# The last half's sums y + down on VectorE for all four blocks, by pairs of batches, and the last ranks from these sums alone

## The chip, the cores and the metric

The kernel runs on one core of one Trainium2 chip. The metric is the device time of one execution in microseconds (us). It is measured from outside the program; the span of the profile, which runs from the first to the last recorded instruction, lies inside it.

## What is computed

The input x holds 8 batches of 128 tokens with 512 features, all in f32. Four layers are added to it in turn, each with a residual: x becomes x + layer(x). The output is the x after the fourth.

```
x = x + L0(x)   # x W0^T + gated low-rank experts, top 2 of 8
x = x + L1(x)   # x W1^T, W1 quantized by a codebook, plus a low-rank delta
x = x + L2(x)   # down(silu(gate(x)) * up(x)), 1376 wide, each of the three with adapters of rank 16
x = x + L3(x)   # Bx = x B[i]^T (rank 16), then Bx A[i]^T; the adapter i is chosen per batch
```

The change lies where layers 2 and 3 meet at the very end: with y the input of layer 2, the input of layer 3 is y + down, its ranks are (y + down) B[i]^T, and the result is (y + down) + ranks A[i]^T.

## The kernel before

**Layout.** Everything is kept with the features on the partitions. y is a tile of 128 partitions x 4 blocks x 1024 tokens (1024 = 8 batches of 128), where block c holds features 128c to 128c+127. The tokens are worked on in two halves of 512. `half(1)` is the second one, and within it p = 0 and p = 1 are its two pairs of batches, 256 tokens each. A matmul with full precision is made of three fp32r matmuls (`three`, L373 to L376) on operands that ScalarE and VectorE have split in a high and a low part.

**Order of the work.** Each engine has a program written out by hand, and semaphores tie them together. Layer 2 is the body: for each half, eleven tiles of 128 hidden features pass through gate, up and down (`gate`, `up`, `down`, L529 to L574). The down products of a half gather in the four PSUM banks DOWN to DOWN+3, one for each block of y. Everything of the first half (its down, its layer 3, its output) is done while TensorE works on the second half. What is left after the second half's last tile can lie beside nothing. It begins at L715, and the change is in this part.

**The end, as it was.**

1. `t_down` (L549) and `t_select` compute the ranks of the down adapter; ScalarE copies them to td (`stacked_ranks`, L867).
2. `down_lora(1)` (L576) adds the adapter to the four DOWN banks: two matmuls per block, and semaphore s_dn rises after each block.
3. The ranks of layer 3 are gathered in two banks, `ends` = SPARE for pair 0 and UP for pair 1. One call of `b3_pair` (L586) makes one block's contribution to one pair, four small f32 matmuls in four column strips of the array. There were twelve calls: four on y alone for blocks 1 and 3 (L719 to L721); and in `last_results` (L619) eight more, on the sum y + down for blocks 0 and 2, and on down alone for blocks 1 and 3. Since the ranks are linear, y and down can be multiplied apart and meet in PSUM.
4. For that, VectorE added down to y for blocks 0 and 2 as whole halves of 512 tokens (`with_down`, L1278 to L1284), waited until TensorE had read the old y of blocks 1 and 3 (s_yr, L1300), and then added down to these as well. ScalarE had copied down of blocks 1 and 3 to the tile dn (L939 to L941), which both TensorE and VectorE read.
5. Pair by pair VectorE scales and masks the ranks to tm (`last_scaled`, L1286), ScalarE rounds them to t_hi (L945), and VectorE makes td of both (`last_stacked`, L1292). The order on VectorE was scaled 0, scaled 1, stacked 0, stacked 1.
6. TensorE adds blocks 0 and 2 of the sum to the output banks with an identity (L634, four matmuls of 256 columns in f32) and then the product of td with A (L641, four fp32r matmuls for each pair). For both pairs the four L634 matmuls came ahead of all L641.
7. ScalarE copies blocks 0 and 2 of each pair from PSUM to y (L949), VectorE adds blocks 1 and 3 (L1311). Four transfers of 256 KB take the last half to DRAM: SyncE issues one for blocks 0 and 2 of pair 0 (L365) and one each for blocks 1 and 3 of the two pairs (L367), and ScalarE's queue the one for blocks 0 and 2 of pair 1 (L951). The program ends when all have landed (L368).

ScalarE works strictly in the order written: both roundings to t_hi, then the two copies of L949. The wait for GpSimd's last A stack (p_a3) stood behind the identity matmuls.

Of the kernel before, what the change touches and what calls it, by code (L numbers as in the profile page):

```python
# [17 lines left out]
ALU = mybir.AluOpType  # L18
# [7 lines left out]
P = 128  # L26
D = 512
KC = D // P
NB = 8
BT = 128  # L30
TOK = NB * BT
H = TOK // 2
# [15 lines left out]
GATE, UP, TDOWN, SPARE, DOWN = 0, 1, 2, 3, 4  # L48


def program(nc, t):
    with ExitStack() as ctx:
        cursor = [-(-nc.sbuf_base // 64) * 64]

        def sb(name, shape, dt=F32, at=None):
            n = 4
            for s in shape[1:]:
                n *= s
            if at is None and n >= 1024:
                cursor[0] = -(-cursor[0] // WHOLE) * WHOLE  # L60
            off = cursor[0] if at is None else at
            if at is None:
                cursor[0] += -(-n // 64) * 64
            return nc.alloc_sbuf_tensor_at(name, list(shape), dt, offset=off)

        def sem(name):
            return ctx.enter_context(nc.semaphore(name))

        ps = ctx.enter_context(nc.psum_tensor("ps", [P, 8, 512], F32))


        y = sb("y", [P, KC, TOK])
# [41 lines left out]
        region = cursor[0]  # L114
# [19 lines left out]
        wd_hi = sb("wd_hi", [P, 2, D], F32R, at=region + 16 * KB)  # L134
        wd_lo = sb("wd_lo", [P, 2, D], F32R, at=region + 20 * KB)
        bl = sb("bl", [P, 2, 2, 2, P], F32R, at=region + 24 * KB)
        dn = sb("dn", [P, 2, H], at=region)

        act_hi = sb("act_hi", [P, 2, H], F32R, at=region2 + 16 * KB)
        act_lo = sb("act_lo", [P, 2, H], F32R, at=region2 + 20 * KB)  # L140
# [49 lines left out]
        s_delta, s_hlog, s_ght, s_w1t = (sem(n) for n in ("s_delta", "s_hlog", "s_ght", "s_w1t"))  # L190
        s_l0 = [sem("s_l0_0"), sem("s_l0_1")]
        s_l1 = [sem("s_l1_0"), sem("s_l1_1")]
        s_ta, s_g, s_u, s_d, s_td, s_dn, s_t3, s_o3, s_yr = (
            sem(n) for n in ("s_ta", "s_g", "s_u", "s_d", "s_td", "s_dn", "s_t3", "s_o3", "s_yr"))

        a_dc, a_es, a_exp, a_yh, a_w0, a_b0, a_gh, a_w1t = (
            sem(n) for n in ("a_dc", "a_es", "a_exp", "a_yh", "a_w0", "a_b0", "a_gh", "a_w1t"))
# [2 lines left out]
        v_chain, v_rs, v_low, v_w1n, v_dm, v_gate, v_y, v_yl, v_w0, v_b0, v_gh, v_q, v_w, v_w1t = (  # L200
            sem(n) for n in ("v_chain", "v_rs", "v_low", "v_w1n", "v_dm", "v_gate", "v_y", "v_yl", "v_w0", "v_b0",
                             "v_gh", "v_q", "v_w", "v_w1t"))
        v_step, a_step, a_n, a_low, v_own, v_idle, a_dn, a_out = (
            sem(n) for n in ("v_step", "a_step", "a_n", "a_low", "v_own", "v_idle", "a_dn", "a_out"))
        a_z, v_z, a_td, v_sum, v_zero, v_yf, v_tu, a_tg, a_sel, s_sel, v_tm, v_tl, v_act, v_al, v_wg, v_wd, v_bl, v_out = (
            sem(n) for n in ("a_z", "v_z", "a_td", "v_sum", "v_zero", "v_yf", "v_tu", "a_tg", "a_sel", "s_sel", "v_tm", "v_tl", "v_act", "v_al", "v_wg", "v_wd", "v_bl", "v_out"))

        p_chain, p_pad, p_one, p_bd, p_a3, p_b3 = (
            sem(n) for n in ("p_chain", "p_pad", "p_one", "p_bd", "p_a3", "p_b3"))
# [7 lines left out]
        def half(h):  # L217
            return slice(h * H, (h + 1) * H)
# [153 lines left out]
        def _(pe):  # L372
# [64 lines left out]
            for b in range(NB):  # L437
                last = nc.tensor.transpose(ps[:, 4 + b // HB, b % HB * BT:(b % HB + 1) * BT],
                                           gated[:, b].rearrange("p e r -> p (e r)"), ident)
# [146 lines left out]
            def b3_pair(c, p, v, banks, start, stop):  # L586

                for k in range(4):
                    b = 2 * p + k // 2
                    rows, cols = slice(k * 2 * R, (k + 1) * 2 * R), slice(b * BT, (b + 1) * BT)  # L590
                    last = nc.tensor.matmul(ps[rows, banks[p], cols],  # L591
                                            b3[:, c, b].rearrange("p g r -> p (g r)"), v[:, cols],
                                            start=start, stop=stop, skip_group_check=True,
                                            tile_position=(0, k * 2 * R))
                return last
# [17 lines left out]
            ends = (SPARE, UP)  # L613
            out_banks = ((GATE, TDOWN), (DOWN, DOWN + 2))

            def out_room(p, o):
                return ps[:, out_banks[p][o % 2], o // 2 * 2 * BT:(o // 2 + 1) * 2 * BT]

            def last_results():  # L619

                for c in range(KC):
                    if c % 2 == 0:
                        pe.wait_ge(v_sum, c // 2 + 1)
                    else:
                        pe.wait_ge(a_dn, c // 2 + 1)
                    v = y[:, c, half(1)] if c % 2 == 0 else dn[:, c // 2]
                    for p in range(2):
                        last = b3_pair(c, p, v, ends, False, c == KC - 1)
                        if c == KC - 1:
                            last.then_inc(s_t3, 1)  # L630
                for p in range(2):
                    own = slice(H + p * 2 * BT, H + (p + 1) * 2 * BT)
                    for o in (0, 2):
                        nc.tensor.matmul(out_room(p, o), ident, y[:, o, own], start=(o == 0), stop=False,  # L634
                                         skip_group_check=True)
                pe.wait_ge(p_a3, 4)
                for p in range(2):
                    cols = slice(p * 2 * BT, (p + 1) * 2 * BT)
                    pe.wait_ge(v_tl, 1 + p)
                    for o in (0, 2, 1, 3):  # L640
                        last = nc.tensor.matmul(out_room(p, o), a3[:, 2 + p, o * P:(o + 1) * P], td[:, cols],  # L641
                                                start=(o == 1), stop=True, skip_group_check=True)
                        if o >= 2:
                            last.then_inc(s_o3, 1)

            def out_three(h, o, bank):
                if h == 0 and o > 0:
                    pe.wait_ge(v_out, o)
                pe.wait_ge(p_a3, 2 * (h + 1))
                pe.wait_ge(a_td, 2)  # L650
                for p in range(2):
                    cols = slice(p * 2 * BT, (p + 1) * 2 * BT)
                    last = nc.tensor.matmul(ps[:, bank, cols], a3[:, 2 * h + p, o * P:(o + 1) * P], td[:, cols],
                                            start=(h == 0 and p == 0), stop=True, skip_group_check=True)
                last.then_inc(s_o3, 1)

            for h in range(2):
                n0 = NJ * h

                def at(j):  # L660
                    return (n0 + j) // 2, (n0 + j) % 2
# [46 lines left out]
                else:  # L708
                    for o in range(KC):
# [3 lines left out]
                        last = down_part(*at(NJ - 1), o)  # L713
# [1 line left out]
            pe.wait_ge(p_b3, 1)  # L715
            pe.wait_ge(v_out, KC)
            down_lora(1)
            pe.wait_ge(v_yf, 2 * KC)
            for c in (1, 3):  # L719
                for p in range(2):  # L720
                    last = b3_pair(c, p, y[:, c, half(1)], ends, c == 1, False)  # L721
            last.then_inc(s_yr, 1)
            last_results()


        @block.scalar
        def _(act_e):
            def cast(out, in_):
                return nc.scalar.activation(out, in_, ACT.Copy)  # L729
# [137 lines left out]
            def stacked_ranks(k, bank):  # L867
                act_e.wait_ge(s_sel, 3 + k)
                cast(td[:], ps[:, bank]).then_inc(a_td, 1)
# [66 lines left out]
                        split_wgu(*at(j + 2))  # L936
                z_split(2 + 2 * h)
            stacked_ranks(4, GATE)
            for c in (1, 3):  # L939
                act_e.wait_ge(s_dn, KC + c + 1)  # L940
                cast(dn[:, c // 2], ps[:, DOWN + c]).then_inc(a_dn, 1)  # L941
            for p in range(2):
                cols = slice(p * 2 * BT, (p + 1) * 2 * BT)
                act_e.wait_ge(v_tm, 1 + p)
                cast(t_hi[:, cols], tm[:, cols]).then_inc(a_th, 1)  # L945
            for p, bank in enumerate((GATE, DOWN)):
                own = slice(H + p * 2 * BT, H + (p + 1) * 2 * BT)
# [8 lines left out]
        def _(dve):  # L956
# [8 lines left out]
            TT, TS = nc.vector.tensor_tensor, nc.vector.tensor_scalar  # L965
# [309 lines left out]
                z_split(2 + 2 * h)  # L1275
            dve.wait_ge(v_yf, 2 * KC)

            def with_down(o):  # L1278
                if o % 2 == 0:
                    dve.wait_ge(s_dn, KC + o + 1)  # L1280
                else:
                    dve.wait_ge(a_dn, o // 2 + 1)
                v = ps[:, DOWN + o] if o % 2 == 0 else dn[:, o // 2]
                TT(y[:, o, half(1)], y[:, o, half(1)], v, ALU.add).then_inc(v_sum, 1)  # L1284

            def last_scaled(p):  # L1286
                cols = slice(p * 2 * BT, (p + 1) * 2 * BT)
                dve.wait_ge(s_t3, 2 + p)
                nc.vector.scalar_tensor_tensor(tm[:, cols], ps[:, (SPARE, UP)[p], cols], 2.0, pair_mask[:, cols],
                                               ALU.mult, ALU.mult).then_inc(v_tm, 1)  # L1290

            def last_stacked(p):  # L1292
                cols = slice(p * 2 * BT, (p + 1) * 2 * BT)
                dve.wait_ge(a_th, 1 + p)
                nc.vector.scalar_tensor_tensor(td[:, cols], t_hi[:, cols].bitcast(F32), minus_t_lo, tm[:, cols],
                                               ALU.mult, ALU.add).then_inc(v_tl, 1)

            with_down(0)
            with_down(2)
            dve.wait_ge(s_yr, 1)  # L1300
            with_down(1)
            with_down(3)
            last_scaled(0)
            last_scaled(1)
            last_stacked(0)
            last_stacked(1)
            dve.wait_ge(v_sum, KC)
            for p, bank in enumerate((TDOWN, DOWN + 2)):
                own = slice(H + p * 2 * BT, H + (p + 1) * 2 * BT)
                dve.wait_ge(s_o3, KC + 2 * p + 2)  # L1310
# [126 lines left out]
```

## Time and profile before

| | us |
|---|---|
| median of 3 runs | 286.82 |
| lowest and highest | 286.11, 288.55 |
| the profiled execution's own time | 287.04 |
| its span | 285.3 |
| TensorE busy in the span | 279.4 |
| VectorE busy | 171.8 |
| ScalarE busy | 129.3 |
| GpSimd busy | 40.3 |

PE is TensorE's matmuls, PEld its weight loads, DVE VectorE, ACT ScalarE, POOL GpSimd, SP SyncE; SPq and ACTq are their DMA queues. All start times count from the start of the span. An f32 matmul has two records in the trace, an fp32r matmul one.

### The profile page before, as it was taken

Reading aid. Unit: us, or ns where it says so; the run is one execution under the profiler, and the core shown is the slowest. Engines: PE = TensorE matmul, PEld = TensorE weight load, DVE = VectorE, ACT = ScalarE, POOL = GpSimd, SP = SyncE. Lnnn points to the kernel's source line nnn. Section 1 sums busy time; section 2 is a strip of 40 time slices with the busy share of each in tenths; the row PEclk is TensorE's granted clock in tenths of the full one; section 3 lists DMA queues with packets and bytes.
Section 4 is the critical chain, followed back from the end, with each engine's and each line's share of the span. In section 5 each row is a group of like instructions: output and inputs, shape, how many; then the busy total and the mean of one; then the engine's idle time right before and its main releaser. Section 6 shows DMA issues by size and latency. Waiting matters only on the chain.

```text
span 285.3 us, 5006 instructions
## 1 busy us (share of the span) xinstructions
PE 279.4 (98%) x1622; PEld 230.0 (81%) x1622; DVE 171.8 (60%) x289; ACT 129.3 (45%) x234; POOL 40.3 (14%) x37
## 2 busy tenths in 40 slices
PE   8999999999999999999999999999999999999993
PEld 3888888887888888888888888888888888888883
DVE  5899999889986543445533463657664553342253
ACT  2885998436665343234442251454223443231232
POOL 1200200059920000000000000008930000000000
PEclk9999999999999999999999999999999999999998
DMA  7964242222515434333335644226244334500004
GB/s 223 396 222 152 77 107 71 76 71 91 177 48 176 137 133 146 103 134 107 104 123 174 163 140 88 84 98 168 93 139 142 93 125 149 184 0 3 0 2 147
DMA packets 22699, 34.69 MB, mean 122 GB/s; under 512 B 2900, under 2 KB 14036, under 8 KB 22676
## 3 DMA queue, kind: packets, MB, share of 16 engines
q1 hardware_dynamic: 22260, 34.04, 37.6%
q10 hardware_dynamic: 416, 0.35, 0.4%
q8 instruction: 13, 0.21, 0.3%
q14 instruction: 10, 0.08, 0.1%
HBM read 32.29 MB, written 2.10 MB: 121 GB/s over the span
## 4 chain that ended last, share of the span: by engine, by line
PE 98%; DVE 0%; DVEq 0%; issue 0%
PE ps L374 27%; PE ps L375 27%; PE ps L376 27%; PE ps L524 4%; PE ps L403 3%; PE ps L557 2%; PE ps L393 2%; PE ps L385 1%; PE ps L591 1%; PE ps L582 1%; PE ps L482 1%; PE ps L634 1%; PE ps L456 1%; PE ps L494 1%; PE ps L493 1%; PE ps L600 0%
## 5 line engine op out<-in xcount | busy, mean ns | idle before, releaser
L374 PE MATMUL ps<-y_hi,wgu_hi 128*128 128x512 f32 x176 | 68.7, 390 | 0.0
L375 PE MATMUL ps<-y_lo,wgu_hi 128*128 128x512 f32 x176 | 68.6, 390 | 0.0
L376 PE MATMUL ps<-y_hi,wgu_lo 128*128 128x512 f32 x176 | 68.5, 389 | 0.0
L885 ACT ACTIVATE silu_g<-ps 128x512 f32<-128x512 f32 x22 | 13.1, 595 | 81.8 <-PE ps L524 81.8
L376 PEld LDWEIGHTS ps<-y_hi,wgu_lo 128*128 128x128 f32 x176 | 33.0, 188 | 6.9
L374 PEld LDWEIGHTS ps<-y_hi,wgu_hi 128*128 128x128 f32 x176 | 33.0, 188 | 6.9 <-issue 0.2
L375 PEld LDWEIGHTS ps<-y_lo,wgu_hi 128*128 128x128 f32 x176 | 33.1, 188 | 6.5
L374 PE MATMUL ps<-act_hi,wd_hi 128*128 128x512 f32 x88 | 34.8, 396 | 0.0
L375 PE MATMUL ps<-act_lo,wd_hi 128*128 128x512 f32 x88 | 34.5, 392 | 0.0
L376 PE MATMUL ps<-act_hi,wd_lo 128*128 128x512 f32 x88 | 34.3, 389 | 0.0
L968 DVE TENSOR_TENSOR wgu_lo<-wgu,wgu_hi 128x1024 fp32r<-128x1024 f32 x22 | 27.4, 1243 | 6.0 <-ACT wgu_hi L729 6.0
L1353 POOL CAST bd<-bdr 128x512 fp32r<-128x512 f32 x4 | 3.1, 785 | 141.8 <-DMA bdr<-bd_dram 141.6
L729 ACT ACTIVATE wgu_hi<-wgu 128x1024 fp32r<-128x1024 f32 x22 | 23.0, 1047 | 0.1
L1185 DVE TENSOR_TENSOR act_a<-silu_g,ps 128x512 f32<-128x512 f32 x12 | 8.2, 687 | 23.9 <-ACT silu_g L885 12.0
L968 DVE TENSOR_TENSOR wd_lo<-wd,wd_hi 128x512 fp32r<-128x512 f32 x22 | 16.9, 766 | 5.4 <-ACT wd_hi L729 5.4
L374 PEld LDWEIGHTS ps<-act_hi,wd_hi 128*128 128x128 f32 x88 | 16.6, 189 | 3.5 <-issue 0.6
L376 PEld LDWEIGHTS ps<-act_hi,wd_lo 128*128 128x128 f32 x88 | 16.5, 188 | 3.6
L1168 DVE SCALAR_TENSOR_TENSOR bl<-bl,consts,blr 128x512 fp32r<-128x512 f32 x22 | 19.3, 876 | 0.0
L375 PEld LDWEIGHTS ps<-act_lo,wd_hi 128*128 128x128 f32 x88 | 16.6, 189 | 2.7
L729 ACT ACTIVATE act_hi<-act_a 128x512 fp32r<-128x512 f32 x12 | 7.6, 632 | 23.7 <-DVE act_a L1185 23.7
L744 ACT ACTIVATE w1q<-w1q,cbt 128x512 f32<-128x512 f32 x24 | 16.0, 718 | 4.5 <-DVE w1q L1063 4.5
L1185 DVE TENSOR_TENSOR act_b<-silu_g,ps 128x512 f32<-128x512 f32 x6 | 4.1, 687 | 22.7 <-ACT silu_g L885 11.5
(157 smaller groups left out, 453.2 us busy)
## 6 DMA issues: line engine op xcount, KB each, us to landing
wgu<-wgu_dram SPq DMA_DIRECT2D x22, 512.0 KB, 3.4
blr<-bgu_dram SPq DMA_DIRECT2D x88, 64.0 KB
wd<-wd_dram SPq DMA_DIRECT2D x22, 256.0 KB, 3.8
y<-x_dram SPq DMA_DIRECT2D x4, 512.0 KB, 7.3
out_dram<-y SPq DMA_DIRECT2D x7, 256.0 KB, 3.2
w<-w_dram SPq DMA_DIRECT2D x2, 512.0 KB, 6.3
w_room<-w_dram SPq DMA_DIRECT2D x2, 512.0 KB, 8.9
bdr<-bd_dram SPq DMA_DIRECT2D x8, 128.0 KB
```

What stands on the lines that cost most here:

```text
L374: nc.tensor.matmul(out, w_hi, r_hi, start=start, stop=False, skip_group_check=True)
L375: nc.tensor.matmul(out, w_hi, r_lo, start=False, stop=False, skip_group_check=True)
L376: return nc.tensor.matmul(out, w_lo, r_hi, start=False, stop=stop, skip_group_check=True)
L393: nc.tensor.matmul(ps[:, o], lora1[:, 0, o * P:(o + 1) * P], lora1[:, 1], start=True, stop=True).then_inc(s_delta, 1)
L403: last = nc.tensor.matmul(out, y[:, c, b * BT:(b + 1) * BT], aw[:, c], start=(c == 0), stop=(c == KC - 1))
L524: last = nc.tensor.matmul(ps[:, bank, p * 2 * BT:(p + 1) * 2 * BT], bl[:, s, p, which], tt[:, h, p * 2 * BT:(p + 1) * 2 * BT], start=False ...
L729: return nc.scalar.activation(out, in_, ACT.Copy)
L744: nc.scalar.activation(w1q[:, o], w1q[:, o], ACT.Identity, bias=step[:, k - 1:k]).then_inc(a_step, 1)
L885: nc.scalar.activation(silu_g[:, s], ps[:, GATE], ACT.Silu).then_inc(a_silu, 1)
L968: return TT(out, whole, hi.bitcast(F32), ALU.subtract)
L1168: nc.vector.scalar_tensor_tensor(whole, whole.bitcast(F32), minus_b_lo, blr[:, s].rearrange("p a u f -> p (a u f)"), ALU.mult, ALU.add).th ...
L1185: TT(act[j], silu_g[:, s], ps[:, UP], ALU.mult).then_inc(v_act, 1)
```

## The change

TensorE waits for p_a3 at the start of the last part. The four calls of `b3_pair` on y alone are gone, and so are dn, its two copies on ScalarE, and the semaphores s_yr and a_dn. VectorE adds down to y for all four blocks in eight instructions of 256 tokens, first the four of pair 0, then one of pair 1, then the scaling of pair 0, the other three of pair 1, and the remaining three steps in the order stacked 0, scaled 1, stacked 1. TensorE makes the ranks from these sums alone: eight calls of `b3_pair`, each after the sum it needs. The identity matmuls of pair 0 stand behind pair 0's ranks, and those of pair 1 behind pair 0's A product. The list of ScalarE's and of SyncE's steps is otherwise as it was.

```diff
@@ TensorE, last_results @@
-                for c in range(KC):
-                    if c % 2 == 0:
-                        pe.wait_ge(v_sum, c // 2 + 1)
-                    else:
-                        pe.wait_ge(a_dn, c // 2 + 1)
-                    v = y[:, c, half(1)] if c % 2 == 0 else dn[:, c // 2]
-                    for p in range(2):
-                        last = b3_pair(c, p, v, ends, False, c == KC - 1)
-                        if c == KC - 1:
-                            last.then_inc(s_t3, 1)
-                for p in range(2):
+                pe.wait_ge(p_a3, 4)
+                def wholes(p):
                     own = slice(H + p * 2 * BT, H + (p + 1) * 2 * BT)
                     for o in (0, 2):
                         nc.tensor.matmul(out_room(p, o), ident, y[:, o, own], start=(o == 0), stop=False,
                                          skip_group_check=True)
-                pe.wait_ge(p_a3, 4)
-                for p in range(2):
+                def third(p):
                     cols = slice(p * 2 * BT, (p + 1) * 2 * BT)
                     pe.wait_ge(v_tl, 1 + p)
                     for o in (0, 2, 1, 3):
...
+                for p in range(2):
+                    for c in range(KC):
+                        pe.wait_ge(v_sum, KC * p + c + 1)
+                        last = b3_pair(c, p, y[:, c, half(1)], ends, c == 0, c == KC - 1)
+                    last.then_inc(s_t3, 1)
+                    if p == 0:
+                        wholes(0)
+                third(0)
+                wholes(1)
+                third(1)
@@ TensorE, ahead of last_results @@
-            pe.wait_ge(v_yf, 2 * KC)
-            for c in (1, 3):
-                for p in range(2):
-                    last = b3_pair(c, p, y[:, c, half(1)], ends, c == 1, False)
-            last.then_inc(s_yr, 1)
@@ ScalarE @@
-            for c in (1, 3):
-                act_e.wait_ge(s_dn, KC + c + 1)
-                cast(dn[:, c // 2], ps[:, DOWN + c]).then_inc(a_dn, 1)
@@ VectorE @@
-            def with_down(o):
-                if o % 2 == 0:
-                    dve.wait_ge(s_dn, KC + o + 1)
-                else:
-                    dve.wait_ge(a_dn, o // 2 + 1)
-                v = ps[:, DOWN + o] if o % 2 == 0 else dn[:, o // 2]
-                TT(y[:, o, half(1)], y[:, o, half(1)], v, ALU.add).then_inc(v_sum, 1)
+            def with_down(o, p):
+                own, cols = slice(H + p * 2 * BT, H + (p + 1) * 2 * BT), slice(p * 2 * BT, (p + 1) * 2 * BT)
+                dve.wait_ge(s_dn, KC + o + 1)
+                TT(y[:, o, own], y[:, o, own], ps[:, DOWN + o, cols], ALU.add).then_inc(v_sum, 1)
...
-            with_down(0)
-            with_down(2)
-            dve.wait_ge(s_yr, 1)
-            with_down(1)
-            with_down(3)
+            for c in range(KC):
+                with_down(c, 0)
+            with_down(0, 1)
             last_scaled(0)
+            for c in range(1, KC):
+                with_down(c, 1)
+            last_stacked(0)
             last_scaled(1)
-            last_stacked(0)
             last_stacked(1)
-            dve.wait_ge(v_sum, KC)
+            dve.wait_ge(v_sum, 2 * KC)
```

## Rows read from the trace of the kernel before

**Rows 1.** The page: busy us by engine; GpSimd's tenths and TensorE's clock in 40 slices
```profile
PE 279.4 (98%) x1622; PEld 230.0 (81%) x1622; DVE 171.8 (60%) x289; ACT 129.3 (45%) x234; POOL 40.3 (14%) x37
...
POOL 1200200059920000000000000008930000000000
PEclk9999999999999999999999999999999999999998
```

**Rows 2.** The chain of waits, from 265 us on: start, us, what
```profile
265.13 0.23 PE ps L374
...
275.09 2.76 PE ps L591 x96
277.84 1.92 PE ps L634 x8
...
281.03 0.60 DVEq L52
```

**Rows 3.** The timeline of DVE, ACT and queues at the end: start, us, what
```profile
274.49 1.29 DVE L1284 TENSOR_TENSOR y<-y,ps 128x512 f32<-128x512 f32 x2 [2.48 <-PE ps L582]
...
280.34 1.28 DVE L1311 TENSOR_TENSOR y<-y,ps 128x512 f32<-128x512 f32 x2 [0.86 <-PE ps L641]
...
280.04 1.09 ACT L729 ACTIVATE y<-ps 128x512 f32<-128x512 f32 x2 [1.14 <-PE ps L641]
281.15 0.43 ACTq L951 DMA_DIRECT2D out_dram<-y  x1
...
280.67 0.39 SPq L365 DMA_DIRECT2D out_dram<-y  x1
281.10 1.02 SPq L367 DMA_DIRECT2D out_dram<-y  x2
```

**Rows 4.** Windows of the tail: stretch, length, busy by engine, PEclk, DMA share, GB/s
```profile
281.50:281.60 0.10, 0.00 (x0) 0.00 (x0) 0.10 (x1) 0.00 (x0) 0.00 (x0) 1.00 0.14 51
281.60:281.70 0.10, 0.00 (x0) 0.00 (x0) 0.03 (x1) 0.00 (x0) 0.00 (x0) 1.00 0.77 276
...
283.50:284.00 0.50, 0.00 (x0) 0.00 (x0) 0.00 (x0) 0.00 (x0) 0.00 (x0) 0.61 1.10 385
...
284.40:284.50 0.10, 0.00 (x0) 0.00 (x0) 0.00 (x0) 0.00 (x0) 0.00 (x0) 0.50 0.22 62
```

**Rows 5.** The timeline of DVE in the router: four products of 256 columns from PSUM
```profile
24.25 1.42 DVE L1043 TENSOR_TENSOR gated<-ps,gates 128x256 f32<-128x256 f32 x4
```

**Rows 6.** The timeline of ACT and of PE's weight loads in the last part
```profile
273.16 0.60 ACT L729 ACTIVATE td<-ps 128x512 fp32r<-128x512 f32 x1 [1.50 <-PE ps L494]
...
273.87 1.00 PEld L582 LDWEIGHTS ps<-td,bd 128*128 128x128 f32 x8 [0.49 <-issue]
...
276.68 0.46 PEld L591 LDWEIGHTS ps<-y,b 128*32 128x32 f32 x16
277.12 0.46 PEld L591 LDWEIGHTS ps<-dn,b 128*32 128x32 f32 x16
277.77 1.59 PEld L634 LDWEIGHTS ps<-y,consts 128*128 128x128 f32 x8 [0.20 <-issue]
279.39 1.11 PEld L641 LDWEIGHTS ps<-td,a 128*128 128x128 f32 x8
```

**Rows 7.** The timeline in narrow windows: each step of scaled, rounded and stacked
```profile
277.69 0.42 DVE L1289 SCALAR_TENSOR_TENSOR tm<-ps,consts 128x256 f32<-128x256 f32 x1 [0.23 <-PE ps L591]
...
278.03 0.41 DVE L1289 SCALAR_TENSOR_TENSOR tm<-ps,consts 128x256 f32<-128x256 f32 x1
...
278.15 0.42 ACT L729 ACTIVATE t_hi<-tm 128x256 fp32r<-128x256 f32 x1 [2.42 <-DVE tm L1289]
...
278.48 0.42 ACT L729 ACTIVATE t_hi<-tm 128x256 fp32r<-128x256 f32 x1
278.60 0.48 DVE L1295 SCALAR_TENSOR_TENSOR td<-t_hi,consts,tm 128x256 fp32r<-128x256 f32 x1 [0.15 <-ACT t_hi L729]
...
279.00 0.48 DVE L1295 SCALAR_TENSOR_TENSOR td<-t_hi,consts,tm 128x256 fp32r<-128x256 f32 x1
```

**Rows 8.** The timeline of PE at the start: eight warm-up matmuls of 512 columns
```profile
1.19 3.60 PE L385 MATMUL ps<-idle 128*128 128x512 bf16 x8 [1.19 <-DVE idle L975]
```

More of the change, by code:

```diff
@@ L136, in program @@
         bl = sb("bl", [P, 2, 2, 2, P], F32R, at=region + 24 * KB)
-        dn = sb("dn", [P, 2, H], at=region)
         act_hi = sb("act_hi", [P, 2, H], F32R, at=region2 + 16 * KB)
@@ L192, in program @@
         s_l1 = [sem("s_l1_0"), sem("s_l1_1")]
-        s_ta, s_g, s_u, s_d, s_td, s_dn, s_t3, s_o3, s_yr = (
-            sem(n) for n in ("s_ta", "s_g", "s_u", "s_d", "s_td", "s_dn", "s_t3", "s_o3", "s_yr"))
+        s_ta, s_g, s_u, s_d, s_td, s_dn, s_t3, s_o3 = (
+            sem(n) for n in ("s_ta", "s_g", "s_u", "s_d", "s_td", "s_dn", "s_t3", "s_o3"))
         a_dc, a_es, a_exp, a_yh, a_w0, a_b0, a_gh, a_w1t = (
@@ L202, in program @@
                              "v_gh", "v_q", "v_w", "v_w1t"))
-        v_step, a_step, a_n, a_low, v_own, v_idle, a_dn, a_out = (
-            sem(n) for n in ("v_step", "a_step", "a_n", "a_low", "v_own", "v_idle", "a_dn", "a_out"))
+        v_step, a_step, a_n, a_low, v_own, v_idle, a_out = (
+            sem(n) for n in ("v_step", "a_step", "a_n", "a_low", "v_own", "v_idle", "a_out"))
         a_z, v_z, a_td, v_sum, v_zero, v_yf, v_tu, a_tg, a_sel, s_sel, v_tm, v_tl, v_act, v_al, v_wg, v_wd, v_bl, v_out = (
```

## The prediction

> **What bounds the kernel now.** I read the page first: TensorE is busy 98% of the span, at a granted clock of nine tenths or more in every slice but the last [rows 1], so only what TensorE does last, and what follows it, can move the end. The chain of waits then shows which part this is: the rank matmuls L591, the identity matmuls L634 and the A product follow one another on TensorE, and the last link is a DMA queue at 281.03 [rows 2]. All that the change touches starts after 274.4 us.
>
> The chain's last link needs a second look. The first of the last four transfers is issued at 280.67, the others at 281.10, 281.15 and about 281.66 (the end of the two L367 issues, 282.12, less one issue of 0.46) [rows 3]. The windows show data from just before 281.60 on, at some 380 GB/s without a break until about 284.45 [rows 4]. Four transfers of 262,144 bytes are 1.05 MB, which at 380 GB/s is 2.8 us: the DMA engines are full from the first byte to the last. So the end follows from the *first* of the four issues: 0.91 us later data flows, 2.87 us later it is through (0.72 per transfer), 0.85 us after that the span ends at 285.3. The issues behind the first only have to come in time for their turn. That is my main choice, and it decides what every step before is worth.
>
> **The change, step by step.** What goes: two copies on ScalarE, which nothing at the end waited for, and four of twelve b3_pair calls. Two blocks of x16 records start 0.44 us apart and are two calls each [rows 6], so a call is 0.22 us and the four are 0.88 us of TensorE. What comes: VectorE needs eight sums of 256 columns in place of four of 512. No such sum on y and PSUM is in the trace. The nearest row is the product of 256 columns with a PSUM source in the router: four in 1.42 us [rows 5]; with about 0.42 for the length of one, as the 256-column steps of the end have [rows 7], they start (1.42 − 0.42)/3 = 0.333 us apart. Bounds: below, half of the 0.60 at which the two 512-column sums follow each other (1.29 − 0.69) [rows 3], so 0.30; above, that 0.60 itself, should the columns not count. I take 0.335, the row that has the same shape and sources.
>
> The handoffs come from the same rows. td is ready at 273.76 and the weight load that waits for it starts at 273.87: 0.11 from an engine to an idle TensorE. From the weight load of a pair's last b3_pair call (277.12) to tm (277.69) it is 0.57 [rows 6, 7]. From tm's end 278.11 to t_hi 0.04, from t_hi's end 278.57 to td 0.03; the pace is 0.34 for tm, 0.33 for t_hi, 0.40 for td [rows 7]. An identity matmul is 0.405 ((279.39 − 277.77)/4), so a pair's two are 0.81; an A product of four matmuls is (1.11 − 0.19)/7 × 4 = 0.53; from its weight load to ScalarE's copy it is 0.65 (279.39 to 280.04), to VectorE's sum 0.95 (280.34) [rows 3, 6].
>
> Now the new end, in times of the profiled span.
>
> - Sums of pair 0: first at 274.49 as before (same semaphore), then 274.83, 275.16, 275.50, the last done at 275.91. The down_lora banks keep ahead of them (last matmul issued near 274.8). The sum for pair 1's block 0 runs to 276.25.
> - TensorE: pair 0's last call at 275.91 + 0.11 = 276.02, tm(0) at 276.59 to 277.01, where it was 277.69: 1.10 earlier. The identity matmuls of pair 0 fill TensorE from 276.24 to 277.05 and nothing waits for TensorE in that time.
> - The queue on VectorE: tm(0) stands in front of the other three sums of pair 1, and VectorE stands still from 276.25 to 276.59. Those sums start at 276.93, 277.26, 277.60 and end at 278.01. Behind them waits td(0), which was ready to go at 277.50 and now runs 277.93 to 278.41.
> - Pair 1: last call at 278.12, tm(1) at 278.69 to 279.11, where it was 278.03: 0.66 later. t_hi(1) 279.15 to 279.57, td(1) 279.60 to 280.08, where it was 279.00 to 279.48: 0.60 later. TensorE in between: A product 0 from 278.52 to 279.05, identity matmuls of pair 1 to 279.86, idle, A product 1 from 280.19. Before it followed A product 0 directly, at about 279.92, so that is 0.27 later.
> - ScalarE: the copy of pair 0 stands behind t_hi(1), so it starts at 279.15 + 0.33 = 279.48 and ends at 280.08, its data long there. The first issue is then at 280.11 against 280.67: **0.56 earlier**. VectorE's sum of pair 0 waits for td(1): 280.00 to 280.69, issue 280.76. The copy of pair 1 runs 280.84 to 281.44, issue 281.46; the last sum 281.14 to 281.83, issue 281.88, 0.2 later than before.
> - DMA: the data are ready at issue + 0.91, so 281.02, 281.67, 282.37, 282.79. The turns at 0.72 each begin at 281.02, 281.74, 282.46, 283.18. Each is there in time, the last with 0.39 to spare. The last byte is through at 283.89, 0.56 before 284.45.
>
> So the profiled execution's 287.04 would become 286.48. The profiled execution stood 0.22 above the median of the runs shown (286.82), so the forecast for the median is 286.3, 0.2% less. A measurement of this kernel tells a change from none at about 1%, that is 2.9 us, more than this whole last stretch could plausibly give back. The 0.88 us taken off TensorE does not show as such, because TensorE now waits for VectorE between the calls (0.335 for a sum against 0.22 for a call). The wait for p_a3, now ahead of everything, costs nothing: GpSimd's last busy slice is the 30th of 40, which ends at 214 us [rows 1].
>
> What the trace has for the clock: TensorE's last weight load ended at 280.50 [rows 6], and the granted clock was still 1.00 a microsecond later, 0.61 on average from 283.5 to 284.0 and 0.50 after [rows 4]. The new waits of TensorE are 0.1 to 0.4 us each, so I leave the clock at its upper level.
>
> **Rivals.**
>
> *Small sums don't pack (slower than before).* Place: VectorE, seven sums on the way to pair 1's ranks (four of pair 0, three of pair 1). If the next sum starts only when the one before has ended, the pace is 0.415 in place of 0.335, and 7 × 0.08 = 0.56 us eats the earlier first issue to the last hundredth; that is the point from which this case decides. At the upper bound, 0.60, it is 7 × 0.265 = 1.86 us, a first issue 1.3 us later than before, 288.3 on the profiled execution. Handoffs that cost more than my rows say add to the same sum. For it: the changed end has eight DVE-to-TensorE handoffs with TensorE idle, and I have one such row. Against it: the router's four products do pack. I price it at +0.3: 286.82 + 0.3 = 287.1. Chance 0.17.
>
> The Trainium skill speaks against the change here: the page "VectorE: DVE Perf Modes", in its section on the TRN2 errata, says that Vector instructions pay a fixed latency each and advises tiles of 512 elements or more; its formula (N + 151)/0.96 is 424 ns for 256 columns and 691 for 512. The trace agrees on the lengths (0.42 and 0.69), but its starts are closer together than the lengths. Were the formula the pace, the new end would be an estimated 0.6 us later than I say, so none gained.
>
> *The last issue decides (slower by little).* If the printed chain is right and the end hangs on the last transfer's issue, the end moves with it, from 281.66 to 281.88: +0.2, 287.0 on the median. For it: the chain ends in that queue. Against it: the windows are full from 281.7 on. It would become true if the last issue came after 283.18 − 0.91 = 282.27. Chance 0.12.
>
> *More is gained.* If VectorE's pace is 0.30 and handoffs are as short as t_hi to td (0.03), the path of pair 1 shrinks by 7 × 0.035 + 3 × 0.08 = 0.5 and the first issue is 1.05 earlier: 285.8. Chance 0.08.
>
> *The clock falls.* With TensorE in small pieces the granted clock could drop to its lower level in the last 5 us. The warm-up matmuls of 512 columns take 3.60 us for eight, 0.45 each [rows 8], against 0.23 for a step of 512 columns in the chain of the body [rows 2]: so each matmul would take about twice its time. Then A product 0 and the identities of pair 1 (0.53 + 0.81) hold TensorE until about 281.2, A product 1 ends near 282.3, and the last issue slips to about 283.0. Its data run from 283.9 to 284.6, and with the closing 0.85 the span is 285.5, 0.2 over before: 287.0 on the median. The page "TensorE: Matmul & The Clock Gate" of the Trainium skill, in its section on a second failure mode, tells of a kernel whose short TensorE pauses between groups made the clock go up and down. The full clock more than a microsecond after TensorE's last work speaks against it here. Chance 0.03.
>
> **How the numbers follow.** Forecast 0.60, the four rivals 0.40 together. The forecast's own range is 285.9 to 286.7. To hold 8 in 10 the range goes down to 285.5 (more gained, and the runs of one kernel lie 0.7 below and 1.7 above their median) and up to 287.4 (small sums don't pack, priced at +0.3, and a part of its way to the bound). All cases lie within 1% but the outermost end of the first rival with an unlucky run: faster by over 1% 0.02, within 1% 0.95, slower by over 1% 0.03.
>
> **What would show it.** In the changed profile: eight sums of y and down, 0.335 apart where none waits; tm(0) near 276.6 and tm(1) near 278.7; DVE waiting some 0.3 for TensorE ahead of tm(0); TensorE waiting for td(1) some 0.3 ahead of the last A product; the first issue near 280.1, the last near 281.9; windows at 380 GB/s from 281.0 without a gap to 283.9; clock 1.00 throughout. Wrong would be: a gap in those windows (then the last issue decides), sums 0.42 or more apart, a first issue at or after 280.67, or a changed pace anywhere before 274 us, where nothing is touched.

## The result, and the profile after

The changed kernel takes 285.62 us (median of 22 runs, 285.18 to 286.24), the kernel before 286.71 in the same comparison (22 runs). The ratio is 0.9955, 95% interval 0.9940 to 0.9971: 1.09 us less on the medians. The forecast was 0.56 less for the profiled execution, and a median of 286.3, which is 0.52 below the 286.82 it started from. The time lies near the lower end of the range given (285.5 to 287.4) and below the forecast's own range (285.9 to 286.7). It moved the way that was said, by more than twice as much. The interval is 0.3% wide, so this comparison tells 0.45% from none; the prediction had put that limit at about 1%.

The profiled execution took 285.58 with a span of 283.8. Its last part, the timeline of VectorE, ScalarE and the queues (start, us, what), answers to [rows 3, 7]:

```profile
273.85 1.74 DVE L1275 TENSOR_TENSOR y<-y,ps 128x256 f32<-128x256 f32 x5 [2.48 <-PE ps L581]
275.81 0.42 DVE L1280 SCALAR_TENSOR_TENSOR tm<-ps,consts 128x256 f32<-128x256 f32 x1 [0.22 <-PE ps L590]
276.16 1.07 DVE L1275 TENSOR_TENSOR y<-y,ps 128x256 f32<-128x256 f32 x3
277.15 0.48 DVE L1286 SCALAR_TENSOR_TENSOR td<-t_hi,consts,tm 128x256 fp32r<-128x256 f32 x1
277.89 0.42 DVE L1280 SCALAR_TENSOR_TENSOR tm<-ps,consts 128x256 f32<-128x256 f32 x1 [0.26 <-PE ps L590]
278.79 0.48 DVE L1286 SCALAR_TENSOR_TENSOR td<-t_hi,consts,tm 128x256 fp32r<-128x256 f32 x1 [0.48 <-ACT t_hi L726]
279.19 0.68 DVE L1302 TENSOR_TENSOR y<-y,ps 128x512 f32<-128x512 f32 x1
280.10 0.69 DVE L1302 TENSOR_TENSOR y<-y,ps 128x512 f32<-128x512 f32 x1 [0.23 <-PE ps L632]
...
278.35 0.42 ACT L726 ACTIVATE t_hi<-tm 128x256 fp32r<-128x256 f32 x1 [1.66 <-DVE tm L1280]
278.67 0.58 ACT L726 ACTIVATE y<-ps 128x512 f32<-128x512 f32 x1
279.87 0.60 ACT L726 ACTIVATE y<-ps 128x512 f32<-128x512 f32 x1 [0.63 <-PE ps L632]
280.50 0.41 ACTq L945 DMA_DIRECT2D out_dram<-y  x1
...
279.27 0.39 SPq L364 DMA_DIRECT2D out_dram<-y  x1
279.90 1.29 SPq L366 DMA_DIRECT2D out_dram<-y  x2
```

The five sums in front end after 1.74 us: (1.74 − 0.41)/4 = 0.33 from one start to the next. VectorE stands still 0.22 for pair 0's ranks (forecast 0.34), and ScalarE's copy of pair 0 (278.67) stands right behind the rounding of pair 1 (278.35). TensorE's weight loads show the handoffs; they answer to [rows 6]:

```profile
273.24 1.01 PEld L581 LDWEIGHTS ps<-td,bd 128*128 128x128 f32 x8 [0.49 <-issue]
...
275.32 0.16 PEld L590 LDWEIGHTS ps<-y,b 128*32 128x32 f32 x8 [0.17 <-DVE y L1275]
275.68 0.73 PEld L625 LDWEIGHTS ps<-y,consts 128*128 128x128 f32 x4 [0.20 <-issue]
276.74 0.81 PEld L590 LDWEIGHTS ps<-y,b 128*32 128x32 f32 x32 [0.33 <-DVE y L1275]
277.75 0.54 PEld L632 LDWEIGHTS ps<-td,a 128*128 128x128 f32 x4 [0.20 <-DVE td L1286]
278.22 0.73 PEld L625 LDWEIGHTS ps<-y,consts 128*128 128x128 f32 x4
279.33 0.53 PEld L632 LDWEIGHTS ps<-td,a 128*128 128x128 f32 x4 [0.38 <-DVE td L1286]
```

Windows of the tail, as in [rows 4]:

```profile
280.10:280.20 0.10, 0.00 (x0) 0.00 (x0) 0.10 (x1) 0.10 (x1) 0.00 (x0) 1.00 0.14 51
280.20:280.30 0.10, 0.00 (x0) 0.00 (x0) 0.10 (x1) 0.10 (x1) 0.00 (x0) 1.00 0.74 266
...
281.50:282.00 0.50, 0.00 (x0) 0.00 (x0) 0.00 (x0) 0.00 (x0) 0.00 (x0) 1.00 1.09 383
282.00:282.50 0.50, 0.00 (x0) 0.00 (x0) 0.00 (x0) 0.00 (x0) 0.00 (x0) 0.71 1.09 383
...
283.00:283.10 0.10, 0.00 (x0) 0.00 (x0) 0.00 (x0) 0.00 (x0) 0.00 (x0) 0.50 0.05 10
```

The DMA engines are full from 280.2 to about 283.0. The granted clock is still 1.00, its upper level of 2.4 GHz, more than a microsecond after the last matmul.

**Two parts of the difference.** The two profiled spans differ by 1.5 us. A part of it lies before the changed code. TensorE's timeline of the start, first of before and then of after:

```profile
4.75 4.85 PE L393 MATMUL ps<-lora 128*128 128x512 f32 x8
9.44 7.58 PE L403 MATMUL ps<-aw,y 128*128 128x136 f32 x64
```

```profile
4.58 4.22 PE L392 MATMUL ps<-lora 128*128 128x512 f32 x8
8.63 7.58 PE L402 MATMUL ps<-aw,y 128*128 128x136 f32 x64
```

The same eight records took 4.85 us in one execution and 4.22 in the other. The lead is 0.81 us at L403 (9.44 and 8.63), 0.63 at the first L438 matmul (27.92, and 27.29 for L437 of the changed kernel), and still 0.63 at the first down_lora matmul (273.90 and 273.27). I therefore measure the last part from the first down_lora matmul to the end of the span: 285.26 − 273.90 = 11.36 us before, 283.81 − 273.27 = 10.54 after, **0.82 less**. All times "into the last part" below count from that matmul.

| into the last part, us | first issue | last issue | end |
|---|---|---|---|
| before | 6.77 | 7.76 | 11.36 |
| changed | 6.00 | 7.55 | 10.54 |

### The profile page after: what moved, and what is told of

Read it like the earlier page. It is cut to its first block, busy times and chain, and to the rows that moved or that the text cites. A ratio compares the mean times of both kernels' runs of the same rounds, so it can differ in the third digit from the quotient of the medians.

```text
span 283.8 us, 4943 instructions
## 1 busy us (share of the span) xinstructions
PE 278.7 (98%) x1590; PEld 228.7 (81%) x1590; DVE 171.9 (61%) x293; ACT 128.4 (45%) x232; POOL 41.4 (15%) x37
## 4 chain that ended last, share of the span: by engine, by line
PE 98%; DVE 0%; issue 0%
PE ps L373 27%; PE ps L374 27%; PE ps L375 27%; PE ps L523 4%; PE ps L402 3%; PE ps L556 2%; PE ps L392 1%; PE ps L384 1%; PE ps L590 1%; PE ps L581 1%; PE ps L481 1%; PE ps L625 1%; PE ps L455 1%; PE ps L493 1%; PE ps L492 1%; PE ps L632 0%
## 5 line engine op out<-in xcount | busy, mean ns | idle before, releaser
L1162 DVE SCALAR_TENSOR_TENSOR bl<-bl,consts,blr 128x512 fp32r<-128x512 f32 x22 | 19.9, 904 | 0.0
L962 DVE TENSOR_TENSOR wd_lo<-wd,wd_hi 128x512 fp32r<-128x512 f32 x22 | 15.6, 707 | 5.4 <-ACT wd_hi L726 5.4
```

What stands on the lines that cost most here:

```text
L962: return TT(out, whole, hi.bitcast(F32), ALU.subtract)
L1162: nc.vector.scalar_tensor_tensor(whole, whole.bitcast(F32), minus_b_lo, blr[:, s].rearrange("p a u f -> p (a u f)"), ALU.mult, ALU.add).th ...
```

## The experiments

Four kernels take the change apart, three move the issues alone, one reorders ScalarE, two run the known kernels again, and one tries for more. In the diffs "-" is the changed kernel unless said otherwise.

**1. The pairing undone.** `with_down(c)` is one sum of 512 columns again; the rank calls go block by block, both pairs after each sum.

```diff
+                wholes(0)
+                wholes(1)
                 third(0)
-                wholes(1)
                 third(1)
...
             for c in range(KC):
-                with_down(c, 0)
-            with_down(0, 1)
+                with_down(c)
             last_scaled(0)
-            for c in range(1, KC):
-                with_down(c, 1)
+            last_scaled(1)
             last_stacked(0)
-            last_scaled(1)
             last_stacked(1)
```

> The changed kernel with the pairing undone: four sums of whole halves (512 columns, 0.60 apart), each from PSUM, the eight rank calls on these sums alone, and from there the order of before (both scalings, both stackings; all four identity matmuls ahead of both A products). Measured from the first down_lora matmul to the end of the span (11.36 us before, 10.54 changed). My theory, that the end follows from the first output issue and that the gain of the change comes from pair 0 running ahead: the last sum ends 2.5 us after the first begins, pair 0's scaling comes 0.1 to 0.2 earlier than before, the first issue about 0.1 earlier, so 11.25. Rival, that the gain comes from the smaller number of rank matmuls (0.88 us of TensorE fewer): near the changed kernel, 10.5 to 10.7.

Measured: first issue 6.58, end 11.17; time 286.42 against 286.85, ratio 0.9973 (0.9954 to 0.9992). The end expected from the first issue (11.25) is within 0.08. The rival, that fewer rank matmuls make the gain, is out: this kernel makes only eight rank calls too, and gains 0.19 of the 0.82.

**2. The kernel before, with pair 0's A product ahead of pair 1's identities.**

```diff
@@ against the kernel before @@
+                pe.wait_ge(p_a3, 4)
                 for p in range(2):
                     own = slice(H + p * 2 * BT, H + (p + 1) * 2 * BT)
                     for o in (0, 2):
                         nc.tensor.matmul(out_room(p, o), ident, y[:, o, own], start=(o == 0), stop=False,
                                          skip_group_check=True)
-                pe.wait_ge(p_a3, 4)
-                for p in range(2):
                     cols = slice(p * 2 * BT, (p + 1) * 2 * BT)
                     pe.wait_ge(v_tl, 1 + p)
...
```

> The kernel before with one thing moved: pair 0's A product ahead of pair 1's identity matmuls. First issue expected 0.25 to 0.36 us earlier, last issue 0.3 to 0.4 us later than before. Theory that the first issue decides, as the DMA engines are full from then on: the end is 0.25 to 0.36 earlier, 11.0 to 11.1 from the first down_lora matmul to the end (11.36 before). Rival, the last issue decides: 0.3 to 0.4 later, 11.7.

Measured: first issue 6.41, last issue 8.08, end 11.00; time 286.21 against 286.85, ratio 0.9976 (0.9955 to 0.9996). The queue on SyncE:

```profile
279.85 0.39 SPq L365 DMA_DIRECT2D out_dram<-y  x1
...
281.52 0.37 SPq L367 DMA_DIRECT2D out_dram<-y  x1
```

With the first down_lora matmul at 273.44 these are 6.41 and 8.08. The last issue comes 0.32 later than before and the end 0.36 earlier: the last issue does not set the end.

**3. Pairs, but the ranks from y and down apart.**

```diff
@@ against the kernel before @@
-            with_down(0)
-            with_down(2)
+            for p in range(2):
+                with_down(0, p)
+                with_down(2, p)
             dve.wait_ge(s_yr, 1)
-            with_down(1)
-            with_down(3)
+            with_down(1, 0)
+            with_down(3, 0)
             last_scaled(0)
+            with_down(1, 1)
             last_scaled(1)
             last_stacked(0)
             last_stacked(1)
+            with_down(3, 1)
```

TensorE makes the last four calls of pair 0, then those of pair 1, and then identities and A product of pair 0 and of pair 1.

> The other half of the change undone: pair by pair as in the changed kernel, but the ranks of blocks 1 and 3 again from y and from down apart (ScalarE's two copies are back, twelve calls in place of eight), so that TensorE waits for fewer sums. Order on TensorE: early calls, pair 0, pair 1, identities 0, A 0, identities 1, A 1. Theory, that the changed kernel's path is VectorE's sums and the handoffs and not TensorE's number of calls: tm(1) comes about 1.1 us earlier than in the changed kernel, the first issue about 0.5 earlier (5.5 us after the first down_lora matmul against 6.0), and the end 10.0 from the first down_lora matmul. Rival, that fewer matmuls are what counts: four calls more, 0.9 later than changed, about 11.4.

Measured: first issue 6.04, end 10.63; time 286.01 against 286.85, ratio 0.9973 (0.9947 to 0.9998). Both expectations for the end miss (10.0, and 11.4 for the rival). TensorE's weight loads and VectorE:

```profile
274.68 1.25 PEld L591 LDWEIGHTS ps<-y,b 128*32 128x32 f32 x48
275.91 0.46 PEld L591 LDWEIGHTS ps<-dn,b 128*32 128x32 f32 x16
276.35 0.46 PEld L591 LDWEIGHTS ps<-y,b 128*32 128x32 f32 x16
276.78 0.46 PEld L591 LDWEIGHTS ps<-dn,b 128*32 128x32 f32 x16
```

```profile
276.71 0.42 DVE L1295 SCALAR_TENSOR_TENSOR tm<-ps,consts 128x256 f32<-128x256 f32 x1
...
277.58 0.42 DVE L1295 SCALAR_TENSOR_TENSOR tm<-ps,consts 128x256 f32<-128x256 f32 x1
277.92 1.05 DVE L1301 SCALAR_TENSOR_TENSOR td<-t_hi,consts,tm 128x256 fp32r<-128x256 f32 x2
```

Twelve calls in an unbroken row (274.68 to 277.24) hold tm(1) back to 4.01 into the last part, 0.61 earlier than the 4.62 of the changed kernel and not the 1.1 I had said; tm(0) comes at 3.14, where the changed kernel has 2.54. And I had put pair 0's stacking behind pair 1's scaling on VectorE (277.92). So there the number of calls does set the pace. Either way to make the ranks ends within 0.09 us of the other: TensorE is busy through in the one, waits for sums in the other.

**4. TensorE's order undone, the pairs kept.**

```diff
-                third(0)
                 wholes(1)
+                third(0)
                 third(1)
```

> The changed kernel with TensorE's order of before at one place: the identity matmuls of pair 1 ahead of pair 0's A product. The A product of pair 0 then starts about 0.8 us later, ScalarE's copy of pair 0 waits for it (5.85 in place of 5.40 after the first down_lora matmul) and the first issue comes at 6.45. Theory: end at 11.0 (10.54 changed, 11.36 before). Rival, that the order of these two is free since the last issue stays where it is: 10.54.

Measured: first issue 6.50, end 11.08. This order is worth 0.54 of the 0.82. The other 0.28 is 0.19 for ranks from the sums alone (experiment 1) and 0.09 for VectorE's pairs without this order (11.17 − 11.08).

**5. The first issue late.** One line on ScalarE, between its two loops:

```diff
+            cast(silu_g[:, 0], silu_g[:, 1])
             for p, bank in enumerate((GATE, DOWN)):
```

> The changed kernel with one idle copy of 512 columns on ScalarE (0.49 us) between pair 1's rounding and pair 0's copy to y. Pair 0's copy and the first issue come 0.49 us later, and pair 1's copy and the last issue do not move (ScalarE has 0.63 us free ahead of pair 1's copy). The copy's data are not used. Theory that the first issue decides: first issue 6.49 and end 11.03 after the first down_lora matmul (6.00 and 10.54 without). Rival, the last issue decides: 10.54 as before.

Measured: first issue 6.52, end 11.10, with ScalarE's own issue at 7.24 as before (7.23). The end moved by 0.56, as much as the first issue (0.52) to 0.04. SyncE's second issue moved too, from 6.63 to 6.96; the last one did not (7.56).

**6 and 7. The last issue late**, by one idle sum and by two:

```diff
             for p, bank in enumerate((TDOWN, DOWN + 2)):
+                if p == 1:
+                    for _ in range(1):
+                        TT(silu_g[:, 0], silu_g[:, 0], silu_g[:, 1], ALU.add)
```

With two, each adds a block of silu_g to itself, `TT(silu_g[:, k], silu_g[:, k], silu_g[:, k], ALU.add)`. The idle sums' results are not used.

> The changed kernel with one idle sum of 512 columns on VectorE between its last two sums, so that the last one starts some 0.3 us later and with it the last issue (7.46 becomes 7.75), while the first stays. Theory that the first issue decides: the last transfer's turn comes at about 9.07 and its data are ready at 7.75 + 0.91 = 8.66, so nothing moves, 10.54. Rival, the last issue decides: 10.84.

> The changed kernel with two idle sums of 512 columns on VectorE between its last two sums, so that the last issue comes about 0.9 us later, at 8.35 after the first down_lora matmul, while the first stays at 6.00. Its data are ready at 8.35 + 0.91 = 9.26, after its turn at 9.07. Theory that the first issue decides as long as the others come in time: the end moves by 0.2, from 10.54 to 10.7. Rival, the last issue decides: by 0.9, to 11.4.

Measured: with one, last issue 7.84 (0.29 later) and end 10.54, unchanged. With two, last issue 8.44 (0.89 later) and end 10.90. Windows of the latter:

```profile
281.60:281.70 0.10, 0.00 (x0) 0.00 (x0) 0.00 (x0) 0.00 (x0) 0.00 (x0) 1.00 0.99 348
281.70:281.80 0.10, 0.00 (x0) 0.00 (x0) 0.00 (x0) 0.00 (x0) 0.00 (x0) 1.00 0.44 134
...
281.90:282.00 0.10, 0.00 (x0) 0.00 (x0) 0.00 (x0) 0.00 (x0) 0.00 (x0) 1.00 0.00 0
282.00:282.20 0.20, 0.00 (x0) 0.00 (x0) 0.00 (x0) 0.00 (x0) 0.00 (x0) 1.00 0.62 225
```

Here the rule ends, and the gap shows it: the engines run dry at 281.8 and start on the last transfer at about 282.05, 0.9 after its issue at 281.17. The end moved by 0.36 where 0.2 was expected: the turn was at 9.07 (281.80) as said, but the issue came 0.09 later, and the transfer, alone on the engines, took 0.83 to 282.88 in place of 0.72.

**8. ScalarE's copy of pair 0 ahead of its rounding of pair 1.**

```diff
             for p, bank in enumerate((GATE, DOWN)):
...
                 cast(y[:, 0:KC:2, own], ps[:, bank].rearrange("p (o n) -> p o n", o=2)).then_inc(a_out, 1)
+                if p == 0:
+                    cols = slice(2 * BT, 4 * BT)
+                    act_e.wait_ge(v_tm, 2)
+                    cast(t_hi[:, cols], tm[:, cols]).then_inc(a_th, 1)
```

> The changed kernel with ScalarE's copy of pair 0 ahead of its rounding of pair 1. The first issue comes 0.37 us earlier, at 5.63, but pair 1's stacking and with it VectorE's sum of pair 0 and all of pair 1 come 0.43 later: second issue 7.06, last issue 7.98. If only the first issue counted, the end would be 10.17. By my account of turns the second transfer's data are ready at 7.97, after the first has ended at 7.26, so the engines stand still for 0.7 and the end is 7.97 + 3 x 0.72 + 0.75 = 10.88, later than in the changed kernel.

Measured: issues at 5.64, 7.06, 7.65 and about 7.98, end 10.91, within 0.03 of the account. Windows:

```profile
281.10:281.20 0.10, 0.00 (x0) 0.00 (x0) 0.10 (x1) 0.10 (x1) 0.00 (x0) 1.00 0.19 52
281.20:281.40 0.20, 0.00 (x0) 0.00 (x0) 0.20 (x1) 0.20 (x1) 0.00 (x0) 1.00 0.00 0
...
281.60:281.80 0.20, 0.00 (x0) 0.00 (x0) 0.17 (x1) 0.00 (x0) 0.00 (x0) 1.00 0.06 20
281.80:282.00 0.20, 0.00 (x0) 0.00 (x0) 0.00 (x0) 0.00 (x0) 0.00 (x0) 1.00 0.90 323
```

An earlier first transfer is worth nothing if the second comes too late: the engines stand still for 0.6 us.

**9 and 10. Both kernels again.**

> The kernel before, unchanged, timed against itself and profiled a second time. The comparison of the change gave 1.09 us, of which the last part shows 0.82. Theory A, the rest (some 0.27) is the varying start and no property of the programs: the first down_lora matmul is at any of 273.2 to 274.0, the last part is 11.36 within 0.03, the ratio to itself is 1 within 0.002. Theory B, the kernel before starts later each time: 273.9 again.

> The changed kernel as it is, beside the three others on the same chip and for a second profile of its first stage. In the first profiles 0.63 us of the difference lay before 21 us, where both programs are the same, and 0.82 in the last part. Theory, that the first stage varies from execution to execution: the last part is again 10.54 within 0.03, the time up to the first down_lora matmul is anywhere from 273.2 to 274.0, and the ratio to before is 0.996 to 0.998. Rival, that the shorter program starts faster each time: 273.3 again, and in the kernels built on the one before (e2, e3) 273.9.

Measured: the last part of before is 11.36 and that of the changed kernel 10.54. The first down_lora matmul stands at 273.31 in the kernel before (273.90 the first time) and at 273.76 in the changed one (273.27 the first time): the lead has changed sides. In the other nine profiles it is at 272.73 to 273.83. Two of these nine lie outside the 273.2 to 274.0 expected. So the 0.63 us ahead of the change is no property of either program. The changed kernel's ratio is 0.9939 (0.9917 to 0.9961) this time, 285.62 against 286.85, and so below the 0.996 to 0.998 expected. The kernel before against itself gives 0.9989 (0.9974 to 1.0004), 286.43 against 286.61.

**11. A try at more.** `odd_out(0, o, bank)` adds one block of pair 0's result, 256 columns; each of the two has a transfer of its own.

```diff
             last_scaled(1)
...
+            dve.wait_ge(s_o3, KC + 2)
+            odd_out(0, 1, TDOWN)
             last_stacked(1)
...
+            odd_out(0, 3, TDOWN)
...
```

> A try at a better kernel. In the changed one VectorE waits 0.48 us ahead of pair 1's stacking. There it now adds block 1 of pair 0's result, and this block leaves in a transfer of its own (128 KB) ahead of ScalarE's blocks 0 and 2; block 3 follows behind the stacking. Issues expected at 5.70, 6.1, 6.55, 7.3, 7.55 after the first down_lora matmul, data from 6.61 with gaps below 0.1, end at 10.4 against 10.54 of the changed kernel. The time would be 0.14 us less, which the rounds can hardly tell; against before the ratio would be about 0.996. Rival: the fifth issue and the smaller transfer cost as much as they bring, 10.54 or more.

Measured: issues at 5.78, 6.16, 6.63, 7.37 and 7.70, end 10.60; 285.81 against 286.79, ratio 0.9965 (0.9953 to 0.9976). The first issue is 0.22 earlier and the end 0.06 later than in the changed kernel: the later issues slipped by 0.14, and the data took 9.85 − 6.62 = 3.23 us in place of 2.88. Behind the small first transfer the DMA share falls to 0.54 (280.40 to 280.60) and 0.70 (to 280.80), so the engines are not full from the first byte on. The rival's end (10.54 or more) is what came. The changed kernel stays the best one measured.

## Why the prediction came out as it did

**Right: what sets the end.** In the kernels without a gap in the windows (before, changed, 1 to 6) the end follows the first issue by 4.54 to 4.59 us while the last issue moves between 7.55 and 8.08. The printed chain of the changed kernel ends in the last VectorE sum (280.10), an instruction that could be 0.29 later at no cost (experiment 6). In the kernel before, the prediction read the chain's last link, `DVEq L52`, as a DMA queue. It is VectorE's own sequencer, so the printed chain said nothing of the transfers; the choice of the first issue came from the windows, and that is what the runs bear out.

**Right but for one wait: the order of events.** Each wait forecast is in the trace: VectorE in front of tm(0), td(0) behind pair 1's sums, TensorE ahead of the last A product, ScalarE's copy behind t_hi(1). The sums are 0.33 apart (forecast 0.335). So the rival of sums that do not pack is out. The estimate that took the formula of the Trainium skill's page "VectorE: DVE Perf Modes", in its section on the TRN2 errata, as a pace (0.424) is out with it for this case: the lengths agree (0.42), the starts are closer (0.33).

One wait was not forecast. The prediction let the identity matmuls of pair 0 fill TensorE while "nothing waits" for it. In the trace pair 1's first sum is done at 275.59, and its rank call starts at 276.74, behind them. Its four calls then run in one unbroken row of 0.81 us, so the last of them starts near 277.31 (277.55, the end of the row, less the 0.24 that one call's loads take), 0.08 behind the last sum's end at 277.23.

**Wrong: the size of one term, the handoff from VectorE over TensorE to tm.** From the first sum to the first issue the forecast is 280.11 − 274.49 = 5.62, the trace 279.27 − 273.85 = 5.42. Of the 0.20 missing, 0.14 are there at tm(0) (2.10 forecast, 1.96 measured). I had taken 0.11 us from the end of a sum to the weight load and 0.57 from there to tm. The fourth sum begins near 274.85 (three starts after 273.85) and ends at 275.27, the last call's load begins at 275.32 and tm(0) at 275.81: 0.05 and 0.49. Both terms came from a single row each. The 0.57 came from a call in an unbroken stream. TensorE's matmuls, first before, then changed:

```profile
277.22 0.62 PE L591 MATMUL ps<-dn,b 128*32 128x128 f32 x16
```

```profile
275.32 0.42 PE L590 MATMUL ps<-y,b 128*32 128x128 f32 x8
275.68 1.13 PE L625 MATMUL ps<-y,consts 128*128 128x256 f32 x4
276.74 1.08 PE L590 MATMUL ps<-y,b 128*32 128x128 f32 x32
```

Before, the call's matmuls start 0.10 behind its weight load (277.12); in the changed kernel the idle TensorE starts both at 275.32. Experiment 3's last call is in a stream too, and from its load to tm it takes 0.58 (277.00 to 277.58). The 0.11 had ScalarE as the sender, and TensorE's last matmul ahead of that load ran from 273.42 to 273.81, so which of the two held the load at 273.87 is open.

At tm(1) the same term is 277.89 − 277.23 = 0.66, close to the 0.68 forecast, and pair 1's calls run in a stream again, behind the wait not forecast. With the 0.05 and 0.49 of tm(0) it would be 0.54, by estimate 0.12 less; no run tried it. So tm(1) adds only 0.02, and the copy and the issue behind it 0.04. A last 0.05 lies in the transfers (4.54 from first issue to end, 4.59 before); why is open. Together 0.82 in place of 0.56.

**Outside of the forecast: the rest of the measured 1.09 us.** The last part explains 0.82, and without the rest, 0.27, the miss would be half as large. Every timed comparison here shows more than its last part does: 0.43 for 0.19 (1), 0.64 for 0.36 (2), 0.84 for 0.73 (3), 0.98 for 0.76 (11), 1.23 for 0.82 (the changed kernel again), and 0.18 for nothing (the kernel before against itself). So a remainder of 0.1 to 0.4 us appears whatever the edit, and without any. The spans of these timed runs are on record to 0.1 us. Their medians differ by 0.02 to 0.23 more than the last parts (the changed kernel again: 1.05 of the 1.23), so a part of the remainder seems to lie outside the span. The start moved by more than all of it from profile to profile, but thirteen profiles don't show that it explains the medians; the cause stays open.

**Luck.** The rival "more is gained" named 285.8 at a chance of 0.08, and the measured 285.62 is nearer to it than to the forecast. Of its two reasons the shorter handoffs came in part (0.05 where it had 0.03), the pace of 0.30 did not (0.33); the 0.27 that no part of the change explains does the rest. Its number is luck.

**The first reason for a gain was not the one that the change names.** Ranks from the sums alone bring 0.19 (experiment 1), and a kernel without them is only 0.09 behind (experiment 3). The pairs pay because TensorE's order lets pair 0 out early: 0.54 of the 0.82 is one move of two matmuls, which brought 0.36 in the kernel before.

## What to carry to other kernels

When the last transfers keep the DMA engines full from the first byte, the first issue sets the end and the others have slack, to be counted as turns; look for the gap in the windows before trusting the last link of the chain. Then work towards the first output at the expense of the last, but only until the second transfer or the last one misses its turn. A difference below one per cent needs a landmark in the trace from which both kernels are measured, as the start, alike in all these programs, moved by up to 1.2 us here.

## What the runs showed of the hardware

- For these transfers of 256 KB from SBUF to DRAM it is 0.91 us from the issue to the first data (279.27 to just before 280.20 in the changed kernel). A transfer that finds the engines idle and runs alone moves its data in another 0.83 (experiment 7 with two sums). From the last data, between 283.0 and 283.1, to the end of the span at 283.81 it is 0.7 to 0.8.
- Between the rank calls in column strips and full matmuls TensorE's weight loads stop. The identities of pair 0 wait 0.20 us with everything ready (printed as "issue"). The calls of pair 1 wait 0.33 after them, put down to VectorE's sum; yet the sum for the first of them was done at 275.59, 1.15 us earlier. In both places the first load of the new shape starts 0.06 to 0.07 us before the end that the trace gives the last matmul of the old one (275.68 against 275.74, 276.74 against 276.81). From one full matmul to the next the loads run ahead: in the kernel before the first A product's load starts at 279.39, while the last identity matmul runs to 279.76 (277.77 and 1.99). So they seem to wait for the old shape to finish; no run tried it, nor an order with fewer such changes.
- The eight records of L393 (L392 in the changed kernel) took 4.85 and 4.22 us in two executions of the same code.
